# Eight attention heads: output weights as the stationary operand, transposed features in DRAM, part of the transposes on TensorE, heads unrolled

## The diff under test

- The features' transposed f16 parts (`XT1`, `XT2`) no longer lie in SBUF for all batches. `l1_prepare` stores them in DRAM (`xT_rows`), and the heads load them for each half of a batch's heads.
- The high part of tiles 4 to 7 of each unit is transposed by TensorE into `psG` and evicted by VectorE; the DMA queue transposes only the high parts of tiles 0 to 3 and all low parts.
- The high part of tiles 0 and 4 is made by GpSimd instead of ScalarE.
- The output weights are the stationary operand: two products of 512 columns, one into each half of `psY`'s partitions, instead of eight of 64 columns. The sum stays transposed (`H2T`), and a new function turns it back once.
- The high part of the row sums' reciprocals is made by ScalarE instead of VectorE.
- The loop body holds the eight heads of one batch; the first and the last batch stand outside of it. The tables are read in place.

```diff
@@ l1_heads
+    BY_PE = (4, 5, 6, 7)
+    BY_POOL = (0, 4)
+    BY_ACT = (1, 2, 3, 5, 6, 7)
...
         def phases(eng, unit):
-            unit(0, 0, first=True)
-            unit(1, 1, second=True)
-            with eng.Fori(1, U // 2 - 1) as i:
-                unit(2 * i, 0)
-                unit(2 * i + 1, 1)
-            unit(U - 2, 0)
-            unit(U - 1, 1, last=True)
+            for k in range(HEADS):
+                unit(0, k)
+            with eng.Fori(1, B - 1) as b:
+                for k in range(HEADS):
+                    unit(b, k)
+            for k in range(HEADS):
+                unit(B - 1, k)
...
@@ sync
+                def stage(b, k):
+                    reach(sp, S["scores"], NT * HEADS * b if k else NT * (HEADS * (b - 1) + 4))
+                    apart(sp, c)
+                    for n, X12 in enumerate((XT1, XT2)):
+                        for rows in (slice(0, D), slice(D, P)):
+                            sp.dma_start(X12[k][rows, :], st["xT_rows"][bass.ds(P * b + D * n, D), :]).then_inc(xt[k], 16)
...
-                    sp.wait_ge(S["hi"], g + 1)
-                    apart(sp, c)
-                    sp.dma_start_transpose(EH[half][:, :, cols(r)], Hn[:, r, :]).then_inc(hi_turned[r], 16)
+                    if t not in BY_PE:
+                        wait_high(sp, u, t)
+                        apart(sp, c)
+                        sp.dma_start_transpose(EH[half][:, :, cols(r)], Hn[:, r, :]).then_inc(hi_turned[r], 16)
...
@@ gpsimd
+                def high(u, t):
+                    pool.wait_ge(S["exps"], NT * u + t + 1)
+                    wait_high_free(pool, u, t)
+                    apart(pool, c)
+                    pool.tensor_copy(Hn[:, t % 4, :], Z[:, t % 4, :]).then_inc(S["hi_pool"], 1)
...
@@ tensor
+                def turn_high(u, t):
+                    n = BY_PE.index(t)
+                    wait_high(pe, u, t)
+                    if n:
+                        pe.wait_ge(S["e_hi"], len(BY_PE) * u + n)
...
+                    for j in range(NT):
+                        last = pe.transpose(psG16[:, cols(j)], Hn[:, t % 4, cols(j)], c["ident16"][:, :])
+                    last.then_inc(S["e_ps"], 1)
...
-                    for t in range(4):
-                        pe.matmul(psY[:, cols(t, D)], OT[:, cols(t)], TW[q][:, WLIN:WLIN + D], start=True, stop=False)
-                        last = pe.matmul(psY[:, cols(t, D)], yr[:, cols(t)], TW[q][:, WOUT:WOUT + D],
-                                         start=False, stop=True)
-                    last.then_inc(S["h2_ps"], 1)
+                    pe.matmul(psY[0:D, :], tab[:, k, WLIN:WLIN + D], OT[:, :], start=True, stop=True)
+                    pe.matmul(psY[D:P, :], tab[:, k, WOUT:WOUT + D], yr[:, :], start=True, stop=True)\
+                        .then_inc(S["h2_ps"], 1)
...
@@ scalar
+                def sums_high(i):
+                    act.wait_ge(S["rinv32"], i + 1)
+                    reach(act, S["r_ps"], i)
+                    act.activation(r16[:, 0, :], rinv[:, :], ACT.Copy, scale=SUM_SCALE).then_inc(S["rinv_hi"], 1)
...
@@ vector
+                def evict_high(u, t):
+                    dve.wait_ge(S["e_ps"], len(BY_PE) * u + BY_PE.index(t) + 1)
+                    reach(dve, S["o_ps"], 2 * u)
+                    apart(dve, c)
+                    dve.tensor_copy(EH[1][:, :, cols(t % 4)], psG16.rearrange("p (j n) -> p j n", n=P))\
+                        .then_inc(S["e_hi"], 1)
...
+def l1_rows(nc, c, H2T, H2):
...
+                    for t in range(NT):
+                        last = pe.matmul(ps[b % 4][:, t, :], H2T[:, b, cols(t)], FOLD[:, :], start=True, stop=True)
+                    last.then_inc(turned, 1)
```

More of the change, by code:

```diff
@@ L1003, with reach @@
 SLOPE = 0.01
+def reach(eng, sem, value):
+    if not isinstance(value, int) or value > 0:
+        eng.wait_ge(sem, value)
 def l1_prepare(nc, w, c, X, st):
@@ L1012, in l1_prepare, with _ @@
         top = m.sb("top", [P, 4, HEADS])
-        bb = m.sb("bb", [P, HEADS, P])
-        lin = m.sb("lin", [P, D])
+        lin = st["lin"]
+        XTt = m.sb("XTt", [P, B, N], F16)
         psM = m.ps("psM", [P, HEADS, D])
         psW = m.ps("psW", [P, HEADS, D])
-        psC = m.ps("psC", [P, D])
+        psC = m.ps("psC", [D, 2])
         psX = [m.ps(f"psX{i}", [P, N], F16) for i in range(2)]
         S = {k: m.sem("l1p_" + k) for k in ("x_hi", "x_lo", "m_ps", "m_abs", "m_max", "pow2", "inv", "scale", "ms",
-                                            "m_hi", "m_lo", "mask", "bb", "w_ps", "lin", "xt_ps", "xt_act", "xt_dve")}
+                                            "m_hi", "m_lo", "zero", "w_ps", "lin", "xt_ps", "xt_act", "xt_dve")}
+        stored = [m.sem(f"l1p_stored{b}") for b in range(B)]
         XP, M12, tab = st["XP"], st["M12"], st["tab"]
         with nc.Block() as block:
+            @block.sync
+            def _(sp):
+                for b in range(B):
+                    sp.wait_ge(S["xt_dve"] if b % 2 else S["xt_act"], b // 2 + 1)
+                    sp.dma_start(st["xT_rows"][cols(b), :], XTt[:, b, :]).then_inc(stored[b], 16)
+                for b in range(B):
+                    sp.wait_ge(stored[b], 16)
             @block.vector
             def _(dve):
-                dve.tensor_copy(bb[:, :, :], bh[:, :].unsqueeze(2).broadcast_to([P, HEADS, P])).then_inc(S["bb"], 1)
                 x = X[:, :, :, :].rearrange("p t b f -> p (t b) f")
@@ L1068, in _ @@
                     .then_inc(S["m_lo"], 1)
-                for b in range(B):
+                for b in range(1, B, 2):
                     dve.wait_ge(S["xt_ps"], b + 1)
-                    dve.tensor_copy(st["XT2"][D:P, b, :], psX[b % 2][D:P, :]).then_inc(S["xt_dve"], 1)
-                    dve.tensor_copy(st["XT2"][0:D, b, :], psX[b % 2][D:P, :]).then_inc(S["xt_dve"], 1)
+                    dve.tensor_copy(XTt[:, b, :], psX[b % 2][:, :]).then_inc(S["xt_dve"], 1)
             @block.gpsimd
             def _(pool):
+                pool.memset(lin[:, :], 0.0).then_inc(S["zero"], 1)
                 pool.wait_ge(S["m_abs"], 2)
@@ L1149, in l1_heads @@
         S = {k: m.sem("l1_" + k) for k in (
-            "scales", "weights", "g_ps", "g_hi", "g_lo", "gt_ps", "gt", "scores", "masked", "bias", "exps", "hi", "lo",
+            "g_ps", "g_hi", "g_lo", "gt_ps", "gt", "scores", "masked", "bias", "exps", "hi", "hi_pool", "lo", "e_ps", "e_hi",
             "o_ps", "rinv32", "rinv_hi", "rinv", "r_ps", "r_copied", "o_scaled", "y_ps", "y", "h2_ps", "h2")}
+        xt = [m.sem(f"l1_xt{k}") for k in range(2)]
         hi_turned = [m.sem(f"l1_hi_turned{r}") for r in range(RING)]
@@ new lines, in wait_high, with wait_high_turned @@
+        def wait_high(eng, u, t):
+            if t in BY_POOL:
+                eng.wait_ge(S["hi_pool"], len(BY_POOL) * u + BY_POOL.index(t) + 1)
+            else:
+                eng.wait_ge(S["hi"], len(BY_ACT) * u + BY_ACT.index(t) + 1)
+        def wait_high_turned(eng, u, t):
+            if t in BY_PE:
+                reach(eng, S["e_ps"], len(BY_PE) * u + BY_PE.index(t) + 1)
+            elif t % 4 + 4 in BY_PE:
+                reach(eng, hi_turned[t % 4], 16 * (u + 1))
+            else:
+                reach(eng, hi_turned[t % 4], 16 * (2 * u + t // 4 + 1))
@@ L1196, in _, with low, unit @@
             def _(pool):
[L1197 to L1202, removed]
+                def high(u, t):
[3 more added lines that the diff above has]
+                    pool.tensor_copy(Hn[:, t % 4, :], Z[:, t % 4, :]).then_inc(S["hi_pool"], 1)
+                def low(u, t):
+                    half, r = t // 4, t % 4
+                    wait_high(pool, u, t)
+                    reach(pool, lo_turned[r], 16 * (2 * u + half))
+                    apart(pool, c)
                     pool.tensor_tensor(out=Ln[:, r, :], in0=Z[:, r, :], in1=Hn[:, r, :], op=ALU.subtract)\
                         .then_inc(S["lo"], 1)
[L1206 to L1218, removed]
-                    for t in range(NT):
[L1220 to L1226, removed]
+                def unit(b, k):
+                    for t in range(NT):
+                        if t in BY_POOL:
+                            high(HEADS * b + k, t)
+                        low(HEADS * b + k, t)
                 phases(pool, unit)
@@ L1242, in g_transpose, with scores @@
                     last.then_inc(S["gt_ps"], 1)
-                def scores(u, q, t):
-                    b, _ = bh(u)
-                    for xt, start in ((XT1, True), (XT2, False)):
+                def scores(b, k, t):
+                    u = HEADS * b + k
+                    if t == 0:
+                        pe.wait_ge(S["gt"], u + 1)
+                    reach(pe, S["masked"], NT * u + t - 1)
+                    for X12, start in ((XT1, True), (XT2, False)):
                         for hf in range(2):
-                            last = pe.matmul(psS[t % 2][:, cols(hf, HALF)], GT[q][:, cols(t)], xt[:, b, cols(hf, HALF)],
```

(192 more changed lines are left out.)

204 lines of the change are left out of this document (74 added, 130 removed).

## The computation

```python
def gat_layer(x, graph, W, b):
    h = x @ W
    s = jnp.einsum('bnd,bmd->bnm', h, h) * graph
    s = jnp.where(s == 0.0, NEG_INF, s)
    a = jax.nn.softmax(s, axis=2)
    return jnp.einsum('bnm,bmd->bnd', a, h) + b
heads = jax.vmap(lambda W, b: gat_layer(flow_x, graph, W, b))(Wh, bh)   # Wh (8, 64, 128)
cat = jnp.moveaxis(heads, 0, 2).reshape(B, N, H * D)
x = jax.nn.leaky_relu(cat, negative_slope=0.01)
out = gat_layer(x, graph, W_out, b_out)                                 # W_out (1024, 64)
```

## Baseline

| | before |
|---|---|
| time, median of 3 | 3430.03 us |
| profiled execution | 3431.64 us, span 3429.9 us |
| PE busy over the span | 2828.0 us (82%) |
| DVE busy | 2511.8 us (73%) |
| ACT busy | 2390.2 us (70%) |
| POOL busy | 1979.6 us (58%) |
| DMA packets | 1141872, 431.27 MB |
| DMA share of q1 | 58.6% of 16 engines' span |

### Profiler output for the unedited kernel

How to read it: one execution, slowest core, us unless ns; L and a number is a source line. 1 busy time by engine, 2 the same in 40 slices (tenths; PEclk the granted TensorE clock), 3 DMA queues, 4 the chain that set the end, 5 groups by cost and what they waited for, 6 DMA issues and landing times. The chain is left out here.

```text
span 3429.9 us, 57614 instructions
## 1 busy us (share of the span) xinstructions
PE 2828.0 (82%) x14852; PEld 1472.3 (43%) x14852; DVE 2511.8 (73%) x4206; ACT 2390.2 (70%) x2995; POOL 1979.6 (58%) x1051
## 2 busy tenths in 40 slices
PE   8884666666687599999999999999997886894996
PEld 5562111111144355555555555555554454453553
DVE  1255999999933778888888888888886898325666
ACT  1234888888832688888888888888886675223665
POOL 1004999999910477777777777777775001003655
PEclk9566999999955699999999999999999998895998
DMA  4103777777710399999999999999997000000000
GB/s 147 29 24 92 209 210 206 207 208 209 208 48 13 67 178 183 183 183 184 183 183 183 183 183 183 183 185 183 183 183 142 1 0 26 2 1 16 7 3 25
DMA packets 1141872, 431.27 MB, mean 126 GB/s; under 512 B 1104368, under 2 KB 1105456, under 8 KB 1141040
## 3 DMA queue, kind: packets, MB, share of 16 engines
q1 hardware_dynamic: 1141808, 430.47, 58.6%
HBM read 153.48 MB, written 6.29 MB: 47 GB/s over the span
## 5 line engine op out<-in xcount | busy, mean ns | idle before, releaser
L1203 POOL TENSOR_TENSOR Ln<-Z,Hn 128x1024 f16<-128x1024 f32 x512 | 1093.5, 2136 | 349.6 <-ACT Hn L1363 345.7
L1412 DVE CUSTOM_DVE_ANT_0 Z<-psS,neg 128x1024 f32<-128x1024 f32 x512 | 625.1, 1221 | 170.4 <-PE psS L1248 147.5
L1353 ACT ACTIVATE Z<-Z,nb,TS 128x1024 f32<-128x1024 f32 x512 | 630.6, 1232 | 128.8 <-DVE nb L1422 127.6
L724 POOL TENSOR_TENSOR X<-elu,cc 128x1024 f32<-128x1024 f32 x256 | 611.3, 2417 | 39.2 <-DVE elu L786 17.7
L1363 ACT ACTIVATE Hn<-Z 128x1024 f16<-128x1024 f32 x512 | 541.2, 1057 | 53.3 <-ACT Z L1353 39.3
L1248 PE MATMUL psS<-XT,GT 128*128 (+1 forms) x2048 | 528.5, 381 | 4.3 <-DVE mx L1412 1.5
L1264 PE MATMUL psAtt<-EH,XP 128*128 128x512 f16 x1024 | 391.5, 382 | 62.8 <-DMA EL<-Ln 60.7
L1265 PE MATMUL psAtt<-EL,XP 128*128 128x512 f16 x1024 | 390.8, 382 | 0.0
L807 ACT ACTIVATE elu<-v,aggP 128x1024 f32<-128x1024 f32 x256 | 294.1, 1149 | 89.8 <-DVE v L778 83.2
L741 PE MATMUL psB<-BS,SEL 128*128 (+1 forms) x512 | 162.4, 400 | 235.1 <-DVE v L778 217.5
L778 DVE SCALAR_TENSOR_TENSOR v<-hT,aggP,psB 128x1024 f32<-128x1024 f32 x256 | 325.5, 1271 | 25.2 <-PE psB L741 24.8
(11 more groups left out here) (312 smaller groups left out, 4943.9 us busy)
## 6 DMA issues: line engine op xcount, KB each, us to landing
cc<-coef_rows SPq DMA_DIRECT2D x512, 256.0 KB, 3.9
EH<-Hn SPq DMA_TRANSPOSE x512, 3.3
EL<-Ln SPq DMA_TRANSPOSE x512, 3.3
adjT<-in_adjT SPq DMA_DIRECT2D x1, 4096.0 KB, 20.0
adjn<-in_adj SPq DMA_DIRECT2D x8, 512.0 KB, 3.7
xTi<-in_xT SPq DMA_DIRECT2D x4, 512.0 KB, 8.1
adjT<-adjH SPq DMA_DIRECT2D x1, 2048.0 KB, 9.6
xT_batch<-in_xT SPq DMA_DIRECT2D x8, 256.0 KB, 3.7
```

The costliest lines, as they stand in the source:

```text
L724: pool.tensor_tensor(out=y[:, k, :], in0=el[:, k, :], in1=cc[:, k, :], op=ALU.mult)\
L1203: pool.tensor_tensor(out=Ln[:, r, :], in0=Z[:, r, :], in1=Hn[:, r, :], op=ALU.subtract)\
L1353: act.activation(Z[:, r, :], Z[:, r, :], ACT.Exp, bias=nb[:, r:r + 1], scale=TS[q][:, 0:1], accum_out=rs[q][:, t:t + 1]).then_inc(S["exps" ...
L1412: dve.tensor_tensor_reduce(out=Z[:, r, :], in0=psS[t % 2][:, :], in1=neg[:, t, :], scale=1.0, scalar=LOWEST, op0=ALU.add, op1=ALU.max, acc ...
```

## Forecast, written ahead of the run

Three engines within two us and two score buffers were to make a unit 21.8 us, saving 70 us; less 18 us turning back, preparation about zero, 8 us loop pauses: -44 to -60 us, 3378 us, range 3320 to 3440.

## On the chip

The edit cost 12.3% of the run time.

The changed kernel takes 3851.66 us (median of 4 runs, 3846.82 to 3853.97) against 3430.48 us before: the ratio is 1.1227, 95% interval 1.1208 to 1.1246. I had predicted 3378 us.

What follows compares the result with a forecast made beforehand.

Steps and rivals of the forecast that it cites:

- The step that failed: VectorE's work per unit in the heads: 19.1 us, less 2.2 us, plus four evictions and a wider addition, giving 20.2 us.
- less two slow r16 operations: VectorE in the heads: two operations of 1.12 us drop out of each unit, saving 2.2 us.
- one microsecond for engines waiting on each other: Heads: with three engines within two us and only two score buffers, a unit takes 21.8 us, not 20.9.
- The queue left the path: DMA queue in the heads: twelve transposes a unit instead of sixteen, 17.0 us plus a little staging, so no longer limiting.
- VectorE's four evictions of turned tiles: VectorE in the heads: four added evictions a unit, 0.69 us each.
- GpSimd's copies: GpSimd in the heads: two added copies a unit of some 1.0 us, bringing its work from 17.1 to 19.2 us.
- The two products with output weights 64 wide: TensorE's output product in the heads: both cost one product, 0.86 us per half instead of 1.73, giving back 1.7 us.
- The other side that I named: Heads: output products don't overlap, TensorE needs 22.6 us, eviction waits make a unit 23.5 us; 3490 us; slower: chance 0.15.
- the turning back of the result: Turning the result back: 64 f32 products of 0.22 us and a block's start and end cost some 18 us.

## Looking back

### Why the prediction was wrong

I had forecast 3378 us, faster; it is 3851.66 us against 3430.48 us before, slower by 12.3%. In what follows a unit is one head of one batch, of which there are 64, and it took 22.9 us before.

**The main cause.** The change moved a four-element copy, the high part of the reciprocal sums, from VectorE to ScalarE, and put it in ScalarE's order behind an exponential of 1.23 us and a copy of 1.06 us. VectorE, which works strictly in its own order, stands for 2.0 us twice a unit until it has the value. The change also took four DMA transposes of a unit away from the queue, which had set the pace, and gave them to TensorE, with one buffer that VectorE has to empty. With the copy put ahead of the exponential, and nothing else altered, the time fell from 3851.66 to 3484.43 us: 367 of the 421 us. The cost is larger than the wait: VectorE's idle time fell by 6 us a unit, its wait for the value by 4.1 us.

The traces fit this chain: VectorE's delay also holds its evictions, for which TensorE's next turned tile waits (3.9 us a unit, 1.5 us with the order mended), and TensorE's delay holds the next scores. TensorE's granted clock was 0.91 on average against 1.00 with the order mended, and its busy time 24.2 us a unit against 21.8. How the 367 us divide between the wait, the evictions and the clock was not isolated. With the old order and all transposes back in the queue the kernel took 3605.24 us (one run), with the mended order and all in the queue 3583.41 us: there the same order is worth 22 us, so the wait became dear by the relief of the queue and the tiles that TensorE turns.

The Trainium skill (Perfetto Trace Analysis, "Tensor Engine Instruction (MATMUL, LD_WEIGHTS)") calls ScalarE, VectorE and GpSimd strict FIFO, which is the strict order that VectorE kept here. The trace agrees: the scores of the mask that starts at 2022.91 were made by TensorE from 2018.81 to 2019.84, and this mask of 1.21 us did not pass the small operation, for which VectorE stood from 2019.70 to 2021.67.

**The step that failed.** The prediction gave VectorE 19.1 us of work a unit, "less two slow r16 operations" of 1.12 us, which are these high parts, and with the added evictions came to 20.2 us; from it, and one microsecond for engines waiting on each other, it made a unit of 21.8 us. The sum of VectorE's work was nearly right: 20.5 us. But the step booked the move as a saving and put the wait for the moved value at nothing. That left VectorE 1.6 us of idle time a unit; it was 9.0 us, 4.1 us of it the wait for the value, and the unit took 29 us.

**The saving itself was mis-sized too.** VectorE made both parts of the sums before: the first operation took 1.12 us on average, and I took that for its own cost. With it gone, the second, 0.36 us before, took 0.70 us in the changed kernel and 0.86 us with the order mended. So the saving was 0.6 to 0.8 us a half, not 1.1. The slowness belongs to what GpSimd has under way, not to the operation (the section on the hardware shows it).

**Steps that held.** The queue left the path: its share fell from 0.97 to 0.62, and to 0.81 with the order mended. VectorE's four evictions of turned tiles were 0.69 us each and GpSimd's copies 1.04 us. The two products with output weights 64 wide, which replace eight of 64 columns, overlap: they start within 0.01 us of each other. A half's product took 1.0 us from the first start to the next scores (2004.11 to 2005.12 in the kernel with the queue turning all tiles), against 1.73 us before and 0.86 us forecast.

**The other side that I named is half there, and it is not the cause.** I gave output products that don't overlap, and TensorE's waits for evictions, for a unit of 23.5 us and 3490 us. The products overlap. The waits for evictions are there, 1.5 us a unit with the order mended, and most of TensorE's idle time then. That this kernel's 3484.43 us lie near 3490 us is luck: the sum for it had TensorE's work too large for a reason that did not come. With the value made first, 32 transposes a unit on TensorE made the kernel 99 us faster than one that leaves all of them to the queue; with the value made last, 246 us slower.

**What is left with the order mended**, 3484.43 against 3431.85 us for the kernel before, run beside it, some 53 us: units of 23.2 us where I had expected 21.8 and before had 22.9 (about 20 us over 64); 1.8 to 2.5 us more in each of the five units at a turn of the longer loop, and 7 us in the second unit, which the kernel before did not have; 24 us behind the heads, with the turning back of the result (18 us forecast); less 9 us ahead of them. What holds a unit at 23.2 us was not isolated: VectorE is busy for 20.6 of it and waits 1.2 us for scores and 0.7 us for GpSimd's low parts; TensorE is busy for 21.8 and waits 1.5 us for evictions.

### What to carry to other kernels

Moving an operation to a less busy engine is priced by when its result arrives, not by its length: find its place in the new engine's order, and what the old engine does until then. A cross-engine wait of two microseconds cost little here as long as the DMA queue set the pace (22 us in all), and became the largest cost when the queue was relieved and TensorE began to wait for the same engine (367 us). So after taking load off the limit, look again at every wait of the engine next in line. Where no engine is nearly full (here none was above 0.83), look at the order of instructions before the amount of work.

### What the runs showed of the hardware

The same four-element operation of VectorE, with two inputs in SBUF, took between 0.16 and 2.1 us in the kernel before. There one started at 2003.69 and took 1.07 us; in the changed kernel one started at 2021.67 and took 1.32. Each ended with the operation that GpSimd had under way (in the changed kernel the first of the two subtractions that start at 2020.85 and last 4.21 us). The kernel before, VectorE and GpSimd:

```profile
2002.61 2.13 POOL L1203 TENSOR_TENSOR Ln<-Z,Hn 128x1024 f16<-128x1024 f32 x1 [0.27 <-ACT Hn L1363]
...
2003.69 1.07 DVE L1441 SCALAR_TENSOR_TENSOR r<-rinv 128x4 f16<-128x4 f32 x1
...
2004.79 0.16 DVE L1444 SCALAR_TENSOR_TENSOR r<-rinv,r 128x4 f16<-128x4 f32 x1
```

GpSimd's operation ends at 2004.74 and VectorE's at 2004.76; the next one, with GpSimd idle, takes 0.16 us. The reciprocal just ahead of it, with one tensor input, took 0.17 us while GpSimd was at work. The Trainium skill (SBUF — State Buffer, "SBUF: two separate sides") describes it as an exclusive lock on ports that GpSimd and a VectorE operation with two SBUF inputs share, held for the whole instruction; the ends agree to 0.02 us. So a tiny operation with two inputs in SBUF cost 0.47 to 1.20 us on average, by kernel, where it was the first of its kind at its place, beside GpSimd operations of 1.04 to 2.13 us, and removing one handed part of the wait to the next (0.36 to 0.86 us). That is not so at every place: with ScalarE's part of the sums made between its exponential and its high copy, VectorE's operation took 0.17 us.

The queue started transposes of 128 x 1024 f16 every 1.43 us in the kernel before. In the kernel with the value made first and all transposes in the queue, four plain copies of 128 KB lie between two transposes at fourteen places. At nine of them these start 4.3 to 5.0 us apart (copies from first start to last end: 2.46 us). At the other five, the turns of a loop whose body holds eight units, it was 8.7 to 9.4 us, with the queue silent for some 4 us ahead of the copies. In the kernel before, whose body holds two units and has no such copies, the transposes at a turn of the loop start 2.02 us apart. Where the loop is entered and left, with the same copies, there is no such silence. So it goes with the turn of the loop and not with the copies; what makes it was not tested.
